# Distances of the gate stage from scaled f16 parts in place of 32-bit ones

### Which function is being tuned?

```python
def ref(x, mask, ...):                                  # x: relu(layernorm(input)), 32 x 512 x 256; mask: adjacency
    ...                                                 # two convolutions over the nodes give x_conv
    s = x @ w_se.T + b_se                               # 3 numbers a node
    sq = jnp.sum(s * s, axis=-1)
    dist = sq[:, :, None] + sq[:, None, :] - 2.0 * jnp.einsum('bnd,bmd->bnm', s, s)
    A = jnp.exp(-dist) * mask
    msg = jax.nn.relu(x @ w_msg.T + b_msg)
    x_nmp = jnp.einsum('bnm,bmd->bnd', A, msg)
    x_in = jnp.concatenate([x_conv, x_nmp], axis=-1)
    gi, gh = x_in @ w_ih.T + b_ih, x @ w_hh.T + b_hh
    ...                                                 # r, z, n of a GRU
    return (1.0 - z) * nn_ + z * x
out = input + ref(relu(layernorm(input)), adj, ...)
```

### What was edited?

The parts of s become f16: `shi` is an f16 copy of s, the rows of `s_right` and `s_left` are f16 high parts or low remainders. A fourth group of rows (9 to 11) holds the product of the two lower parts. To keep s and its squares inside f16, they are scaled by powers of two, from a bound of the weights and the bias that the kernel computes itself; that bound is put into the round trip through memory that the messages' bound already takes. The exponential takes the inverse of the squared scale from a tile.

```diff
@@ -65,7 +65,9 @@
 WT_ROW = RING_WORDS[0]
 FINISHED = {13: (0, 0), 14: (4, 1), 16: (2, 2), 17: (6, 3), 22: (1, 4), 23: (5, 5), 25: (3, 6), 26: (7, 7)}
-S_ROWS = [0, 3, 6, 64, 67, 70, 73]
+S_ROWS = [0, 3, 6, 9, 64, 67, 70, 73]
+S_TOP, Q_TOP = 13, 6
+SQ_RATIO = float(2 ** (2 * (S_TOP - Q_TOP)))
 KI = 2 * KD
 NHH = 3 * D // P
 SQ = 32
@@ -75,19 +77,21 @@
 def distance_rows():
 
-    t = np.zeros((P, 6), np.float32)
-    ar, br, cr, al, bl, cl = range(6)
+    t = np.zeros((P, 7), np.float32)
+    ar, br, cr, al, bl, cl, top = range(7)
+    t[0:64, top], t[64:128, top] = 1, 2.0 ** (Q_TOP - S_TOP)
     t[0:3, ar] = 1
     t[3:6, ar], t[3:6, br] = -1, 1
     t[6:9, ar] = 1
+    t[9:12, ar], t[9:12, br] = -1, 1
     t[0:6, al] = 2
-    t[6:9, al], t[6:9, bl] = -2, 2
+    t[6:12, al], t[6:12, bl] = -2, 2
     t[64:67, ar] = 1
     t[67:70, ar], t[67:70, br] = -1, 1
-    t[64:70, cl] = -1
+    t[64:70, cl] = -SQ_RATIO
     t[70:73, al] = -1
     t[73:76, al], t[73:76, bl] = 1, -1
-    t[70:76, cr] = 1
+    t[70:76, cr] = SQ_RATIO
     return t
 
@@ -133,7 +137,7 @@
     ("raw_ih", (NHH, 2 * D), F32),
 ]
 SIDE = [("xa0", (NB, D), F32), ("xa1", (NB, D), F32), ("h32", (KD, N), F32), ("hh", (KD, N), F16), ("hl", (KD, N), F16)]
-RAW_GATES = [("raw_hh", (NHH, D), F32), ("raw_m", (KD, D), F32), ("raw_s", (D,), F32), ("wm_all", (D,), F32)]
+RAW_GATES = [("raw_hh", (NHH, D), F32), ("raw_m", (KD, D), F32), ("raw_s", (D,), F32), ("wm_all", (KD * P + P,), F32)]
 SPARE = [("odd", (8, KD * D), F32), ("gbc", (4, KD * D), F32), ("last", (KD * D,), F32)]
 TAP_HALVES = [("even", (8, KD * D), F32), ("pair", (8, KD * D), F32)]
 FIRST = [("h_next", (KD, N), F32), ("hs0", (KD, N), F32), ("hh20", (KD, N), F16), ("hl20", (KD, N), F16),
@@ -785,8 +790,10 @@
                 with nc.allow_non_contiguous_dma(reason="a vector is turned into a row"):
                     sp.wait_ge(wm_ready, 1)
                     sp.dma_start(bounds[1, :].rearrange("(k p) -> p k", p=P), wmax[:, NHH:NHH + KD]).then_inc(wm_out, 16)
-                    sp.wait_ge(wm_out, 16)
-                    sp.dma_start(wm_all[:, :], bounds[1, :].partition_broadcast(P)).then_inc(wm_in, 16)
+                    sp.dma_start(bounds[2, 0:P].rearrange("(p a) -> p a", a=1), s_bound[:, :]).then_inc(wm_out, 16)
+                    sp.wait_ge(wm_out, 2 * 16)
+                    sp.dma_start(wm_all[:, :], bounds[1:3, :].rearrange("a n -> (a n)")[0:KD * P + P].partition_broadcast(P))\
+                        .then_inc(wm_in, 16)
             for leaf in range(NALL):
                 g, p = divmod(leaf, NLEAF)
@@ -1050,11 +1057,15 @@
             def gate_max():
                 dve.wait_ge(small_in, 3 * 16)
-                v.tensor_reduce(wmax[:, NHH:NHH + KD], raw_m[:, :, :], AX.X, ALU.max, apply_absolute_value=True)\
-                    .then_inc(wm_ready, 1)
+                glink(v.tensor_reduce(wmax[:, NHH:NHH + KD], raw_m[:, :, :], AX.X, ALU.max, apply_absolute_value=True))
                 v.tensor_reduce(wmax[:, 0:NHH], raw_hh[:, :, :], AX.X, ALU.max, apply_absolute_value=True)
                 dve.wait_ge(s_in, 16 * len(S_ROWS))
                 glink(v.tensor_reduce(wmax[:, NS - 1:NS], raw_s[:, :], AX.X, ALU.max, apply_absolute_value=True))
+                dve.wait_ge(v_in, 16 * (2 + len(S_ROWS)))
+                glink(v.scalar_tensor_tensor(out=s_max[:, :], in0=gw["s_bias"][:, :], scalar=-1.0, in1=gw["s_bias"][:, :],
+                                             op0=ALU.mult, op1=ALU.max))
+                v.scalar_tensor_tensor(out=s_bound[:, :], in0=wmax[:, NS - 1:NS], scalar=16.25 * 16, in1=s_max[:, :],
+                                       op0=ALU.mult, op1=ALU.add).then_inc(wm_ready, 1)
             def gate_input_max():
                 dve.wait_ge(big_in, 16)
@@ -1068,7 +1079,7 @@
                 dve.wait_ge(wm_in, 16)
                 dve.wait_ge(wm_ready, 1)
                 row, spare_row = msg_inv[:, 0, :], msg_inv[:, 1, :]
-                glink(v.tensor_scalar(row, wm_all[:, :], TINY, None, ALU.max))
+                glink(v.tensor_scalar(row, wm_all[:, 0:KD * P], TINY, None, ALU.max))
                 glink(v.scalar_tensor_tensor(out=spare_row, in0=msg_bias[:, 0, :], scalar=-1.0, in1=msg_bias[:, 0, :],
                                              op0=ALU.mult, op1=ALU.max))
                 glink(v.scalar_tensor_tensor(out=spare_row, in0=row, scalar=16.25 * 16, in1=spare_row,
@@ -1093,7 +1104,12 @@
                                       ALU.mult, ALU.mult))
                 v.tensor_copy(gw["gate_inv"][:, :], winv[:, 0:NHH])
                 v.tensor_scalar(gw["gate_half"][:, :], winv[:, 0:NHH], 0.5, None, ALU.mult)
-                glink(v.tensor_scalar(gw["s_inv"][:, :], winv[:, NS - 1:NS], 1.0 / H_SCALE, None, ALU.mult))
+                glink(v.tensor_reduce(s_max[:, :], wm_all[:, KD * P:KD * P + P], AX.X, ALU.max))
+                power_scale(v, glink, s_max[:, :], s_pow[:, :], s_top[:, :], s_back[:, :], S_TOP)
+                v.tensor_tensor(gw["dist_inv"][:, :], s_back[:, :], s_back[:, :], ALU.mult)
+                glink(v.tensor_tensor(s_top[:, :], s_top[:, :], gw["rows"][:, 6:7], ALU.mult))
+                v.tensor_tensor(gw["s_bias"][:, :], gw["s_bias"][:, :], s_top[:, :], ALU.mult)
+                glink(v.tensor_scalar(gw["s_inv"][:, :], winv[:, NS - 1:NS], s_top[:, 0:1], 1.0 / H_SCALE, ALU.mult, ALU.mult))
             def gate_scaled():
@@ -1279,8 +1296,7 @@
         hh = [first["hh20"], sb("hh21", [P, KD, N], F16)]
         hl = [first["hl20"], sb("hl21", [P, KD, N], F16)]
         sf, lin_right, lin_left = sb("sf", [P, N]), sb("lin_right", [P, N]), sb("lin_left", [P, N])
-        shi = sb("shi", [P, N], F32R)
-        s_right, s_left = sb("s_right", [P, N], F32R), sb("s_left", [P, N], F32R)
+        shi, s_right, s_left = (sb(n, [P, N], F16) for n in ("shi", "s_right", "s_left"))
         mg = [sb(f"mg{i}", [P, 2, D]) for i in two]
         mh = sb("mh", [P, NB, D], F16)
         ml = sb("ml", [P, NB, D], F16)
@@ -1502,7 +1518,7 @@
             def exps(n, m):
                 act.wait_ge(dist_ready, count(n, NB, m + 1))
                 wait(act, al_ready, count(n, NB, m - 1))
-                A(ex[m % 2][:, :], pu[m % 2][:, :], ACT.Exp).then_inc(ex_ready, 1)
+                A(ex[m % 2][:, :], pu[m % 2][:, :], ACT.Exp, scale=dist_inv[:, 0:1]).then_inc(ex_ready, 1)
             def mask_high(n, m):
                 act.wait_ge(a_ready, count(n, NB, m + 1))
@@ -1632,7 +1648,7 @@
                                                   (s_left, 3, lin_left, sl_lin, s_left_ready)):
                     dve.wait_ge(lin, count(n, 1, 1))
                     wait(dve, dist_ready, count(n, NB))
-                    v.scalar_tensor_tensor(out=dst[:, :], in0=shi[:, :].bitcast(F32), scalar=rows[:, col:col + 1],
+                    v.scalar_tensor_tensor(out=dst[:, :], in0=shi[:, :], scalar=rows[:, col:col + 1],
                                            in1=part[:, :], op0=ALU.mult, op1=ALU.add).then_inc(done, 1)
             def message_scale(n):
```

More of the change, by code:

```diff
@@ L28 @@
 DT = mybir.dt
-F32, F16, F32R, I32 = DT.float32, DT.float16, DT.float32r, DT.int32
+F32, F16, I32 = DT.float32, DT.float16, DT.int32
 ALU = mybir.AluOpType
@@ L714, in convolution_phase @@
         mb_max, mb_pow, mscale, minv = (sb(n, [P, 1]) for n in ("mb_max", "mb_pow", "mscale", "minv"))
+        s_bound, s_max, s_pow, s_top, s_back = (sb(n, [P, 1]) for n in ("s_bound", "s_max", "s_pow", "s_top", "s_back"))
         (small_in, big_in, s_cleared, s_in, v_in, g_step, g_scaled, g_turned, g_high, g_rest, wm_ready, wm_out,
@@ L1243, in gate_constants @@
         "s_bias": sb("s_bias", [P, 1]),
+        "dist_inv": sb("dist_inv", [P, 1]),
         "msg_inv": sb("msg_inv", [P, 2, D]),
         "msg_bias": sb("msg_bias", [P, 2, D]),
-        "rows": sb("rows", [P, 6]),
+        "rows": sb("rows", [P, 7]),
         "xc_scale": sb("xc_scale", [P, 1]),
@@ L1267, in gate_phase @@
         g = shared["gates"]
-        whh, whl, wih, wil, wmh, wml, wsh, wsl, gate_inv, gate_half, gate_bias, hn_bias, s_inv, s_bias, msg_inv, \
+        whh, whl, wih, wil, wmh, wml, wsh, wsl, gate_inv, gate_half, gate_bias, hn_bias, s_inv, s_bias, dist_inv, msg_inv, \
             msg_bias, rows = (g[n] for n in "whh whl wih wil wmh wml wsh wsl gate_inv gate_half gate_bias hn_bias "
-                              "s_inv s_bias msg_inv msg_bias rows".split())
+                              "s_inv s_bias dist_inv msg_inv msg_bias rows".split())
         two = range(2)
@@ L1847, in build @@
             "h_scratch": nc.dram_tensor("h_scratch", (B, KD, P, N), F32, kind="Internal").ap(),
-            "bounds": nc.dram_tensor("bounds", (2, KD * P), F32, kind="Internal").ap(),
+            "bounds": nc.dram_tensor("bounds", (3, KD * P), F32, kind="Internal").ap(),
             "taps": nc.dram_tensor("tap_scratch", (NLEAF, P, WT_ROW), F16, kind="Internal").ap(),
```

### What did one profiled run look like?

One profiled execution on the slowest core, in us unless ns is written; L12 is line 12 of the kernel. 1 busy time (PEld: TensorE's weight loads), 2 busy tenths in 40 slices (PEclk: granted clock), 3 DMA queues, 4 the chain that ended last, 5 costly groups with the idle time before them and its releaser, 6 DMA issues.

```text
span 2002.2 us, 27756 instructions
## 1 busy us (share of the span) xinstructions
PE 1913.1 (96%) x9114; PEld 937.8 (47%) x9114; DVE 1613.5 (81%) x2162; ACT 1017.8 (51%) x1458; POOL 620.0 (31%) x349
## 2 busy tenths in 40 slices
PE   4898888999999999897999999999999999999997
PEld 4543333444444444344454545454545454545453
DVE  7699997788578858976888888888888888888885
ACT  4735474446444631245555555555555555555553
POOL 1043344445444544441222222212121212121212
PEclk9999999999999999898999999999999999999999
DMA  6223234533544355327353535354545444544441
GB/s 217 87 80 126 100 116 162 185 120 133 182 155 135 118 179 161 95 74 200 64 113 77 108 81 109 80 105 84 103 85 100 88 100 89 98 91 97 92 84 21
DMA packets 264940, 224.87 MB, mean 112 GB/s; under 512 B 142549, under 2 KB 225386, under 8 KB 264618
## 3 DMA queue, kind: packets, MB, share of 16 engines
q1 hardware_dynamic: 247210, 190.19, 38.5%
q10 hardware_dynamic: 17024, 33.56, 4.6%
q0 software_dynamic: 640, 0.28, 0.1%
HBM read 157.39 MB, written 66.59 MB: 112 GB/s over the span
## 4 chain that ended last, share of the span: by engine, by line
PE 53%; DVE 1%; ACT 0%; POOL 0%; issue 0%; POOLq 0%; DVEq 0%; ACTq 0%
PE pg L1749 37%; PE px L1792 8%; PE pu L1769 4%; PE pu L1759 2%; PE pu L1782 1%; DVE mask_t L1625 0%; POOL al L1422 0%; DVE ex L1657 0%; DVE mg L1645 0%; ACT ah L1510 0%; POOLq L1259 0%; ACT L1505 0%; DVE mg L1642 0%; ACT ex L1505 0%; DVE nn L1586 0%
## 5 line engine op out<-in xcount | busy, mean ns | idle before, releaser
L507 PE MATMUL kp<-chs,wring 128*128 128x512 f16 x1984 | 620.9, 390 | 20.4 <-DVE work_room L559 9.0
L427 POOL TENSOR_TENSOR cls<-work_room,chs 128x1048 f16<-128x1048 f32 (+1 forms) x104 | 283.0, 2724 | 408.4 <-ACT chs L421 408.4
L507 PE MATMUL kp<-cls,wring 128*128 128x512 f16 x992 | 386.7, 390 | 0.0
L1422 POOL TENSOR_TENSOR al<-ex,ah 128x512 f16<-128x512 f32 x128 | 163.9, 1281 | 599.5 <-ACT ah L1510 599.5
L507 PEld LDWEIGHTS kp<-chs,wring 128*128 128x128 f16 x1984 | 192.3, 97 | 277.9 <-issue 32.0
L1749 PE MATMUL pg<-ch,y_room 128*128 128x512 f16 x768 | 259.7, 379 | 0.0
L1749 PE MATMUL pg<-nh,y_room 128*128 128x512 f16 x768 | 259.7, 379 | 0.0
L421 ACT ACTIVATE chs<-work_room 128x1048 f16<-128x1048 f32 (+1 forms) x104 | 112.1, 1078 | 255.1 <-PE kp L507 139.8
L1657 DVE SCALAR_TENSOR_TENSOR ex<-ex,mask_t 128x512 f32<-128x512 f32 x128 | 137.9, 1078 | 49.4 <-ACT ex L1505 45.2
L1430 POOL TENSOR_TENSOR out_t<-turned,out_t 128x512 f32<-128x512 f32 x64 | 96.6, 1510 | 252.5 <-DVE turned L1609 252.5
L1510 ACT ACTIVATE ah<-ex 128x512 f16<-128x512 f32 x128 | 80.6, 630 | 174.6 <-DVE ex L1657 172.3
(11 more groups left out here) (269 smaller groups left out, 3369.8 us busy)
## 6 DMA issues: line engine op xcount, KB each, us to landing
wring<-tap_scratch SPq DMA_DIRECT2D x57, 512.0 KB, 3.6
wring<-tap_scratch SPq DMA_DIRECT2D x24, 768.0 KB, 4.5
conv_scratch<-y_room ACTq DMA_DIRECT2D x8, 2048.0 KB, 10.8
spare<-h_scratch SPq DMA_DIRECT2D x32, 512.0 KB, 5.4
spare<-in_adj SPq DMA_DIRECT2D x64, 256.0 KB, 6.6
out_t<-in_x SPq DMA_DIRECT2D x128, 128.0 KB, 3.0
xc_t<-conv_scratch SPq DMA_DIRECT2D x32, 512.0 KB, 9.0
adj_t<-in_adj SPq DMA_DIRECT2D x64, 256.0 KB, 7.2
```

The source lines that it names most:

```text
L427: nc.gpsimd.tensor_tensor(cls[:, leaf % XRING, :, n], source(leaf), chs[:, leaf % XRING, :, n], ALU.subtract)\
L507: last = nc.tensor.matmul(kp[(2 * leaf + ob) % KRING][:, :, :], w[:, t, k, ob * P:(ob + 1) * P], x[:, :, k, t:t + E], start=(i == 0), stop ...
L1422: nc.gpsimd.tensor_tensor(al[m % 2][:, :], ex[m % 2][:, :], ah[m % 2][:, :], ALU.subtract)\
```

### How long did it take before?

| what | value |
|---|---|
| median of 3 runs | 2004.44 us (2004.44 to 2005.08) |
| the profiled execution | 2004.06 us, its span 2002.2 us |
| TensorE, VectorE, ScalarE, GpSimd busy | 96%, 81%, 51%, 31% |
| distance matmul L1782, 128x128 by 128x512 f32, in the gate stage | 497 ns modelled; weight load 318 ns (f16: 98) |
| two distance matmuls and the f16 one before, start to start | 0.69 to 0.70 us; f16 matmuls follow each other every 0.216 us |
| exponential L1505, no tile for bias or scale | 589 ns, 4 a sample |
| s_right and s_left L1635, float32r out, with a scalar tile | 752 and 746 ns; f16 out without one (L1649) 683 ns |
| s_bias in the setup, 7 DMA issues by GpSimd | 771.0 to 774.1 us, each 0.51 us, 1.8 us to landing |

### What was expected?

The prediction took the gate stage to be bound by a chain of ScalarE, VectorE and GpSimd ending in "al". 2004.4 + 8.4 (exponentials) + 4.5 (setup) = 2017, less perhaps 1 us for earlier distances: 2016 us, range 2005 to 2023.

### Faster or slower?

New time over old: 1.0026, so close to no change.

| what | before | with the change |
|---|---|---|
| median of 10 runs | 2004.49 us (2003.61 to 2005.92) | 2009.95 us (2008.49 to 2011.29) |
| the profiled execution, its span | 2004.06 us, 2002.2 us | 2008.49 us, 2006.7 us |
| exponential | 589 ns | 679 ns |
| s_right, s_left | 752, 746 ns | 752, 746 ns |
| weight load of a distance | 318 ns | 114 ns |

The kernel became slower: the ratio is 1.0026, 95% interval 1.0017 to 1.0035, which is 5.5 us. 2016 us had been predicted, which is 6 us too much.

A forecast was written before the change was run, and what follows sets the result against it.

The forecast's parts named there:

- TensorE's gain is eaten: Gate stage: 0.12 us a sample, 4 us in all, saved by TensorE inside the chain mostly becomes a longer wait.
- The 1 us that the forecast took off for the earlier distances: Gate stage: perhaps 1 us less in all where the distances come earlier.
- VectorE gains nothing from f16: Gate stage: the parts on VectorE probably keep their 0.75 us, which goes with a per-partition scalar.
- The price of a scale tile: Exponential on ScalarE: taking its scale from a tile costs about 0.09 us.
- Three exponentials a sample: Gate stage: three exponentials lengthen the chain by 3 x 0.09 = 0.27 us a sample, 8.4 us over 31 samples.
- The setup: Before the gate stage: waiting for bias rows and about nine small operations add 4.5 us together, not hidden.
- The order of the waits: Setup: VectorE waits for bias rows, the bounds' round trip moves with it, TensorE's wait follows; not hidden.
- The first wait: Setup: VectorE waits 3 us for the bias rows, landing some 2 us after issue, before releasing the bounds.
- The new small operations: Setup: about nine small operations at 0.17 to 0.2 us add 1.6 us.

### Why was the prediction right in its direction and wrong in its size?

The kernel became 5.5 us slower (2004.49 to 2009.95 us); 11.5 us had been forecast, with 2005 to 2023 us as the range. Two causes were named, and both are there. About half of the loss is the scale tile of the exponential: 0.09 us a sample, 2.6 us between the first and the last ticks, and the same with the tile alone. The other half is the setup that computes the bound, which lets the gate stage begin 2.6 us later.

**TensorE's gain is eaten: right, and shown.** The prediction held that the 0.12 us a sample that f16 distances save TensorE lie inside a chain of ScalarE, VectorE and GpSimd, at whose end TensorE already waits for GpSimd's "al" (the low part of the masked exponential). With the f16 parts alone, and nothing else of the change, the kernel took 2003.55 us beside 2003.33 (ratio 0.9999, 0.9990 to 1.0008), and a sample 33.52 us, as before (33.53). TensorE, 96% busy, was not the limit: over 29 samples its waits in front of the aggregation summed to 3.6 us before and 7.0 us with f16, so that the gain became waiting to the last 0.12 us. The 1 us that the forecast took off for the earlier distances didn't show either: 29 samples took 972.07 us with the f16 parts and 972.35 without.

**VectorE gains nothing from f16: right.** The two operations that build the operands took 752 and 746 ns before and after.

**The price of a scale tile: right.** 0.09 us was read from another activation with a bias tile (722 ns, 632 without), and the exponential went from 589 to 679 ns. The Trainium skill (ScalarE: Activation LUTs, section "What ACT_TABLE_LOAD costs") gives about 93 ns for each [128,1] pointer operand of an ACTIVATE; the traces agree.

**Three exponentials a sample: this step failed.** The prediction added 0.09 us for each of three exponentials in the chain, the first two and the last, 0.27 us a sample and 8.4 us in all. Measured were 0.09 us a sample, from 33.53 to 33.62, which is 2.6 us over 29 samples. It is the first exponential alone. With the tile in the first only, the kernel before took 2006.81 us and 33.61 us a sample; in all four, 2007.39 and 33.62; in the other three only, 2004.00 beside 2003.33, and 33.53. The first one already released VectorE's first mask (the product of exponential and adjacency): VectorE stood 0.13 us for it before and 0.23 us after. The second one delays only the start of GpSimd's first "al" by 0.09 us more, while VectorE is still busy: "al" took 1.24 us where it had taken 1.33. The last one delays the start of the last mask, which ran beside an "al" of GpSimd and took 1.10 us where it had taken 1.19. In both kernels the mask ends 0.54 us after that "al" (1427.77 and 1427.23 us before, 1430.83 and 1430.29 after). So the end of this mask, beside GpSimd, was set by GpSimd and not by its own start. The chain was read as if each duration in it were the operation's own. The Trainium skill (SBUF — State Buffer, section "Who interferes with whom") says that the port pair which VectorE and GpSimd share is an exclusive lock; that is what such ends look like here, but no run here tried the pair without the sharing.

**The setup: 4.5 us forecast, 4.1 at the spot, 2.6 left at the gate stage.** The order of the waits was as forecast: VectorE waits for the bias rows, the bounds' round trip through memory moves with it, and TensorE waits longer for the scaled weights. The first wait was mis-sized. It was put at 3 us, with the rows landing some 2 us after their issue; VectorE stood 4.99 us, since the last of them landed 3.7 us after its issue was over (774.2 to 777.9 us). The profile before had shown this too: 1.8 us from issue to landing was the median of its seven rows, and the last took 4.4. VectorE itself got most of the wait back, for its next long operation took 2.35 us where it had taken 6.28 beside GpSimd. The chain went through SyncE, which issued the store of the bounds at 778.79 us and not at 774.45, 5.2 us later counted from an operation ahead of the change. VectorE then waited 4.72 us for the bounds in place of 2.24, but the operation behind that wait took 0.29 us in place of 2.26: before, it ran beside one of GpSimd (789.15 to 791.34 us), and now GpSimd's was over (at 791.59) when it began. The new small operations cost 1.7 us, beside the 1.6 forecast: the stretch that holds them took 8.2 us in place of 6.5. TensorE's wait for the scaled weights went from 2.74 to 5.74 us. With the bound replaced by a constant it was 3.59 us, the gate stage was entered 2.1 us earlier than with the change, and the kernel took 2007.39 us beside 2004.15.

The forecast took the setup's loss to reach the gate stage whole; what gave 1.5 us of the 4.1 back on the way stays open. A part may hang on TensorE's clock in single executions. After a second wait of TensorE, near 826 us, of about the same length in both (3.12 and 3.32 us), the granted clock was at the low level for a time in the profile before and not in the one after. The windows of the two profiles, before first (TensorE busy us, granted clock, DMA share, GB/s):

```profile
820.00:840.00 20.00, 16.89 (x67) 0.83 0.33 93
```

```profile
820.00:840.00 20.00, 16.68 (x78) 1.00 0.32 96
```

In the 20 us ahead of these the order is turned round: the clock was 0.83 with the change, and 0.91 before. In all five experiments it was 0.91 in both windows, the same on the whole as with the change. The change's profile ahead of that window, then both windows with the scale tile alone:

```profile
800.00:820.00 20.00, 14.26 (x60) 0.83 0.17 50
```

```profile
800.00:820.00 20.00, 17.96 (x76) 0.91 0.18 53
820.00:840.00 20.00, 16.93 (x73) 0.91 0.41 108
```

And yet the kernel with the change made up 0.9 to 1.7 us between that second wait and the gate stage beside each of the four experiments that leave the setup's waits alone, so that the clock is not the whole of it. Counted from the operation ahead of the change, the gate stage is entered after 214.6 us before, 213.6 to 214.2 us in those four, 215.0 us with the constant and 217.2 us with the change: the setup costs 2.6 us there beside the one execution before, and 3.0 to 3.6 us beside the others.

The measured loss thus adds up, in the profiled executions, to 2.6 us entering the gate stage and 2.6 us within it, beside 5.5 us between the medians.

### What carries over to other kernels?

Find the engine whose work the others wait for at the end of each round, and trace that chain back, before you count what a faster matmul brings: an engine at 96% was not the limit here, and its saved time only lengthened a wait of 0.1 to 0.2 us. Add an operation's longer time once for each place where the next one waits for its end, not once for each time that it runs. Where two engines hold each other up, a later start is paid from the wait inside the neighbour's duration, so compare an operation's duration with its shortest elsewhere (mask: 0.69 us alone, 1.19 beside GpSimd) before you add it to a sum. And a value that must be computed before a long round trip through memory can start delays all behind it; where it waits for a row of transfers, take the landing of the last one and not the median.

### What did the runs show of the hardware?

- A float32r weight load took 318 ns and an f16 one of the same shape 114 ns, but two float32r distances cost TensorE only about 0.05 to 0.07 us more than two f16 ones, from start to start (0.48 to 0.50 us for the pair, 0.43 us): the longer load was nearly hidden.
- A two-input VectorE operation of 128x512 beside one of GpSimd lasted 1.10, 1.19, 1.46 or 1.77 us where it takes 0.69 us alone. The one of 1.19 us took 1.10 when its start came 0.09 us later beside the same GpSimd operation, and one of GpSimd took 1.24 us in place of 1.33 in the same way: the ends stayed.
- A wait of TensorE of 3.12 us was followed by the low clock (0.83 over the 20 us), one of 3.32 us at the same place in another execution was not (1.00), and 3.03 to 3.08 us in the five experiments were (0.91).
- Of seven or eight small transfers that GpSimd issues one after the other, the median landed 1.8 or 2.0 us after its issue and the last one 4.4 or 4.1 us, in one experiment 9.4 us.
